# Routing of the last expert layer moved into the turns of the gated attention before it

## What was changed

The `norm` before `moe3` is taken off the list of parts, and with the logits, the choice, the ranks and the scatter it becomes part of `gated`. In turn b the norm of batch b-1 and the routing of batch b-2 are done; two more passes of the loop follow the four turns. VectorE writes the normalised rows into the scatter buffer `pack` directly, ScalarE copies them to their second place there. `pack` and the routing's buffers are placed behind those of the gated attention. The projection, the turned rows, the logits and the ranks share PSUM bank 7, so each waits for the reader of the one before. GpSimd's order is: three powers (the norm's reciprocal roots), 14 scatters, the fourth power, 18 scatters. `constants`, `place`, `tile_table` and the two halves of `choose` move unchanged but for the bank that they read; the tiles of `moe3` are as they were.

```diff
-                  ("kvg", 2), ("norm", 6), ("gated", 2), ("norm", 7), ("moe3", 0)]
+                  ("kvg", 2), ("norm", 6), ("gated", 2), ("moe3", 0)]
...
         def gated_tensor(pe, use, done):
...
                 if b > 0:
                     pe.wait_ge(g_oT_read.sem, g_oT_read.at(b - 1, READ))
+                    pe.wait_ge(m_hot, 2 * (b - 1) + 1)
...
+            def turn_rows(b):
+                pe.wait_ge(xn_ready, 7 * B + b + 1)
+                pe.wait_ge(g_oT_read.sem, g_oT_read.at(b, READ))
+                if b >= 1:
+                    pe.wait_ge(m_slot, b)
+                for t in range(T):
+                    ins_ = pe.transpose(bank(7)[:, t * P:t * P + P], pack[:, b * T + t, 0, 0:D], ident[:, :])
+                ins_.then_inc(xn_turned, 1)
+
+            def logits(b):
+                pe.wait_ge(xnT_ready, xnT_count(7) - B + b + 1)
+                for t in range(T):
+                    ins_ = pe.matmul(bank(7)[:, t * E:t * E + E], xnT[:, b * S + t * P:b * S + t * P + P],
+                                     mat("L3_ffn_gate_w", 0, E), start=True, stop=True)
+                ins_.then_inc(m_logits, 1)
+
+            def ranks(b):
+                pe.wait_ge(m_hot, 2 * b + 2)
+                if b + 1 < B:
+                    pe.wait_ge(g_oT_read.sem, g_oT_read.at(b + 1, READ))
...
-            for b in range(B):
+            for b in range(B + 2):
                 for s in range(SETS):
-                    scores(b, s)
-                    if s == 1 and b > 0:
+                    if b < B:
+                        scores(b, s)
+                    if s == 0 and b >= 2:
+                        logits(b - 2)
+                    if s == 1 and 1 <= b <= B:
                         av(b - 1, HG - 1)
-                    if s >= 3 and s % 2 == 1:
+                    if s == 2 and 1 <= b <= B:
+                        project(b - 1)
+                    if s >= 3 and s % 2 == 1 and b < B:
                         av(b, (s - 3) // 2)
-                    if s == 2 and b > 0:
-                        project(b - 1)
-            av(B - 1, HG - 1)
-            project(B - 1)
+                    if s == 5 and b >= 2:
+                        ranks(b - 2)
+                    if s == 6 and 1 <= b <= B:
+                        turn_rows(b - 1)
...
         def gated_scalar(act, step, use, done):
...
+            def copy_rows(b):
+                own = slice(b * T, b * T + T)
+                act.wait_ge(xn_turned, xnT_count(7) - B + b + 1)
+                act.copy(xnT[:, b * S:b * S + S], bank(7)).then_inc(xnT_ready, 1)
+                act.copy(pack[:, own, 1, 0:D], pack[:, own, 0, 0:D])
+
+            def gates_of(b):
+                own = slice(b * T, b * T + T)
+                act.wait_ge(m_gap, b + 1)
+                act.wait_ge(m_rows, 1)
+                act.activation(pack[:, own, :, D], gap3[:, own, :], ACT.Sigmoid).then_inc(m_packed, 1)
+
+            for b in range(B + 2):
                 for s in range(SETS):
...
+                    if b < B:
+                        sigmoids(b, s)
+                    if s == 3 and b >= 2:
+                        gates_of(b - 2)
+                    if s == 6 and 1 <= b <= B:
+                        copy_rows(b - 1)
...
         def gated_vector(dve, step, use, done):
...
+            constants()
+            for b in range(B + 2):
+                if b >= 2:
+                    largest(b - 2)
+                if 1 <= b <= B:
+                    copy_oT(b - 1)
+                if b >= 2:
+                    choose(b - 2)
+                if 1 <= b <= B:
+                    residual(b - 1)
+                    moments(b - 1)
+                if b >= 2:
+                    place(b - 2)
+                if 1 <= b <= B:
+                    scale(b - 1)
+            tile_table()
+
+        def gated_pool(pool, step, use, done):
...
+            power(0)
+            power(1)
+            power(2)
+            pool.wait_ge(m_filled, 16 * 2)
+            scatter(0, 0, 2 * T)
+            scatter(1, 0, 6)
+            power(3)
+            scatter(1, 6, 2 * T)
+            scatter(2, 0, 2 * T)
+            scatter(3, 0, 2 * T)
```

More of the change, by code:

```diff
@@ L164, in bank, with carve @@
             return psum[:, 512 * i:512 * (i + n)]
-        def carve(sizes):
-            at, out = 0, {}
+        def carve(sizes, at=0):
+            out = {}
             for name, n in sizes.items():
@@ L819, in flamingo_kernel @@
         SETS = HG * NG // 2
-        gw = carve({"kT": B * KC, "Kz": B * HG * KC, "vs": B * D, "Vz": B * H * 32, "qT": B * S,
-                    "sig": SETS * 2 * S, "oT": S, "x1": S})
+        gated_sizes = {"kT": B * KC, "Kz": B * HG * KC, "vs": B * D, "Vz": B * H * 32, "qT": B * S,
+                       "sig": SETS * 2 * S, "oT": S, "x1": S}
+        gw, GATED_SIZE = carve(gated_sizes), sum(gated_sizes.values())
         kT_g = gw["kT"].rearrange("p (b k) -> p b k", b=B)
@@ L914, in project @@
                 ins_.then_inc(g_av_out.sem, 1)
-            for b in range(B):
-                for s in range(SETS):
-                    scores(b, s)
-                    if s == 1 and b > 0:
+            ones = earlier[:, 1, 0:P]
+            def turn_rows(b):
[6 more added lines that the diff above has]
+                ins_.then_inc(xn_turned, 1)
@@ new lines, in logits @@
+            def logits(b):
[8 more added lines that the diff above has]
+                    pe.wait_ge(g_oT_read.sem, g_oT_read.at(b + 1, READ))
+                own = slice(b * T * E, (b + 1) * T * E)
+                pe.matmul(bank(7)[:, 0:T * E], tri3, sw3["both"][:, own], start=True, stop=False)
+                pe.matmul(bank(7)[:, 0:T * E], ones, sw3["past"][:, own], start=False, stop=True).then_inc(m_ranks, 1)
@@ L922, in gated_tensor @@
                         av(b, (s - 3) // 2)
-                    if s == 2 and b > 0:
-                        project(b - 1)
-            av(B - 1, HG - 1)
-            project(B - 1)
+                    if s == 5 and b >= 2:
+                        ranks(b - 2)
+                    if s == 6 and 1 <= b <= B:
+                        turn_rows(b - 1)
+            pe.matmul(bank(0)[0:1, 0:E], earlier[:, 1, 0:1], past3[:, NT, :], start=True, stop=True).then_inc(m_ranks, 1)
         def gated_scalar(act, step, use, done):
@@ L943, in gated_vector, with sigmoids @@
-        def gated_vector(dve, step, use, done):
-            for b in range(B):
+            def sigmoids(b, s):
+                act.wait_ge(g_scores.sem, g_scores.at(b, s + 1))
+                if b > 0:
+                    act.wait_ge(g_av_out.sem, g_av_out.at(b - 1, s // 2 + 1))
+                n = (b * SETS + s) % 3
+                act.activation(sig[0:KC, s, :, :], bank(2 * n, 2)[0:KC, :].rearrange("p (i q) -> p i q", i=2),
+                               ACT.Sigmoid).then_inc(g_sig.sem, 1)
@@ new lines, in gated_scalar, with constants, largest, choose @@
+            for b in range(B + 2):
+                for s in range(SETS):
+                    if b < B:
[4 more added lines that the diff above has]
+                        copy_rows(b - 1)
+        def gated_vector(dve, step, use, done):
+            def constants():
+                step.mark(dve.tensor_scalar(tri3, earlier[:, 0, 0:P], -1.0, 1.0, ALU.mult, ALU.add))
+                step.mark(dve.tensor_scalar(sw3["base"], slot_no[:, 0:E], float(S * B), -1.0, ALU.mult, ALU.add))
+                step.mark(dve.tensor_scalar(sw3["steps"], slot_no[:, 0:NT], float(P), None, ALU.mult))
+                step.mark(dve.tensor_tensor(sw3["upto"].rearrange("p (a b) -> p a b", a=E),
+                                            slot_no[:, 0:E].unsqueeze(2).to_broadcast([P, E, E]),
+                                            slot_no[:, 0:E].unsqueeze(1).to_broadcast([P, E, E]), ALU.is_ge))
+                step(dve.memset(past3[:, 0, :], 0.0))
+            def largest(b):
+                own = slice(b * T, b * T + T)
+                dve.wait_ge(m_logits, b + 1)
+                step(dve.tensor_tensor(lg3[:, own, :], bank(7)[:, 0:T * E].rearrange("p (n e) -> p n e", e=E),
+                                       row("L3_ffn_gate_b", 0, E).unsqueeze(1).to_broadcast([P, T, E]), ALU.add))
+                dve.sem_inc(m_hot, 1)
+                for n in range(b * T, b * T + T):
+                    step.mark(dve.max(top3[:, n, :], lg3[:, n, :]))
+                step.wait()
+            def choose(b):
+                own = slice(b * T, b * T + T)
+                for n in range(b * T, b * T + T):
+                    step.mark(dve.max_index(idx3[:, n, :], top3[:, n, :], lg3[:, n, :]))
+                step.mark(dve.tensor_tensor(gap3[:, own, 0], top3[:, own, 0], top3[:, own, 1], ALU.subtract))
+                dve.tensor_tensor(gap3[:, own, 1], top3[:, own, 1], top3[:, own, 0], ALU.subtract).then_inc(m_gap, 1)
+                step.wait()
+                step(dve.tensor_copy(idxf3[:, own, 0:2], idx3[:, own, 0:2]))
```

(141 more changed lines are left out.)

## The computation

```python
x = x + tanh(g_xattn[3]) * L3_xattn(layernorm(x), ctx, ctx)   # 16 heads, 77 keys: sigmoid(q k^T) v Wo
x = x + tanh(g_ffn[3])   * L3_ffn(layernorm(x))
# L3_ffn, for each row r of the normalised x:
#   logits = r @ gate_w + gate_b                  (8 experts)
#   top 2 of the logits, softmax over the two: weights w0, w1
#   out = w0 * expert[i0](r) + w1 * expert[i1](r), expert = w2 . gelu . w1 with biases
```

## The kernel as it stood

| | before |
|---|---|
| time, median of 3 runs | 1922.12 us (1918.55 to 1922.59) |
| the profiled execution's own time | 1919.17 us |
| its span | 1917.4 us |
| TensorE matmul busy | 1582.8 us (83%) |
| VectorE busy | 1074.7 us (56%) |
| ScalarE busy | 884.0 us (46%) |
| GpSimd busy | 534.9 us (28%) |
| chain that ended last, by engine | PE 69%, DVE 14%, POOL 6%, ACT 5%, issue 5% |

### Its profile

The page is one execution under the profiler, slowest core; times in us unless marked ns, Lnnn a source line. Parts: engine busy times, 40 slices in busy tenths (PEclk is TensorE's granted clock), DMA queues, the critical chain, the costliest instruction groups (busy, mean ns, idle before and its releaser), DMA issues.

```text
span 1917.4 us, 33801 instructions
## 1 busy us (share of the span) xinstructions
PE 1582.8 (83%) x12315; PEld 1115.6 (58%) x12315; DVE 1074.7 (56%) x2804; ACT 884.0 (46%) x2145; POOL 534.9 (28%) x681
## 2 busy tenths in 40 slices
PE   6766354999999999999788897676999999866196
PEld 4543143577677677677445676454666665523196
DVE  6946765566466466466377664895333333325255
ACT  5744411566466466366376455672222222154053
POOL 3231212243144144144312342871000000121643
PEclk8988655999999999999889998887999999977598
DMA  6695000000000000000000001323000000000123
GB/s 227 205 158 2 1 0 1 1 2 2 1 2 2 1 2 2 1 1 2 1 1 1 1 1 50 94 84 122 17 17 16 16 16 16 0 1 1 51 63 107
DMA packets 53858, 61.74 MB, mean 32 GB/s; under 512 B 22496, under 2 KB 44896, under 8 KB 52688
## 3 DMA queue, kind: packets, MB, share of 16 engines
q1 hardware_dynamic: 51440, 55.12, 12.0%
q0 software_dynamic: 2272, 4.69, 0.7%
HBM read 45.08 MB, written 14.72 MB: 31 GB/s over the span
## 4 chain that ended last, share of the span: by engine, by line
PE 69%; DVE 14%; POOL 6%; ACT 5%; issue 5%; DMA 1%; DVEq 0%; SPq 0%; POOLq 0%; ACTq 0%
PE psum L1351 8%; PE psum L1305 8%; PE psum L1312 6%; PE psum L2188 6%; PE psum L2177 6%; PE psum L2179 6%; PE psum L1279 3%; DVE xn L241 2%; PE psum L2387 2%; DVE junk L1137 2%; PE psum L2397 2%; PE psum L579 2%; ACT work L628 2%; PE psum L1319 2%; PE psum L1360 2%
## 5 line engine op out<-in xcount | busy, mean ns | idle before, releaser
L1256 POOL TENSOR_SCALAR work<-work 128x589 f32<-128x589 f32 x256 | 191.7, 763 | 390.5 <-DVE work L1461 390.5
L1456 DVE TENSOR_SCALAR_CACHE_REDUCE work<-psum 128x589 f32<-128x589 f32 x256 | 191.0, 766 | 111.7 <-PE psum L1305 111.7
L1405 ACT ACTIVATE work<-work 128x589 f32<-128x589 f32 x256 | 200.3, 790 | 50.6 <-DVE work L1456 50.1
L2212 ACT ACTIVATE work<-psum 128x512 f32<-128x512 f32 x128 | 76.5, 598 | 246.9 <-PE psum L2179 246.9
L1305 PE MATMUL psum<-work 64*128 64x384 f32 (+1 forms) x1024 | 161.9, 434 | 3.4 <-DVE work L1456 3.4
L2243 DVE TENSOR_TENSOR work<-work,psum 128x512 f32<-128x512 f32 x128 | 88.0, 688 | 133.4 <-ACT work L2212 133.1
L1351 PE MATMUL psum<-work 128*64 128x128 f32 (+1 forms) x2560 | 154.2, 275 | 0.7 <-DVE work L1467 0.4
L1351 PEld LDWEIGHTS psum<-work 128*64 128x64 f32 (+1 forms) x2560 | 138.8, 136 | 17.5 <-issue 16.1
L1413 ACT COPY work<-psum 128x512 f32<-128x512 f32 x192 | 100.1, 594 | 96.3 <-PE psum L1312 96.3
L1312 PE MATMUL psum<-ident,work 128*128 128x128 f32 x1024 | 139.1, 279 | 0.0
L2177 PE MATMUL psum<-xnT,work 128*128 128x512 f32 x256 | 132.3, 599 | 0.7 <-DVE work L2243 0.7
(11 more groups left out here) (407 smaller groups left out, 3204.7 us busy)
## 6 DMA issues: line engine op xcount, KB each, us to landing
work<-in_bias_dram SPq DMA_DIRECT2D x32, 616.0 KB, 3.8
slots<-filler SPq DMA_DIRECT2D x1, 8640.0 KB, 55.5
work<-in_experts_dram SPq DMA_DIRECT2D x8, 768.0 KB, 4.3
mats<-in_experts_dram SPq DMA_DIRECT2D x4, 1028.0 KB, 11.6
mats<-in_mats_dram SPq DMA_DIRECT2D x1, 2560.0 KB, 10.8
work<-slots SPq DMA_DIRECT2D x39, 65.0 KB, 1.9
mats<-in_mats_dram SPq DMA_DIRECT2D x1, 2048.0 KB, 11.3
work<-parts SPq DMA_DIRECT2D x4, 512.0 KB, 5.7
```

The lines of the kernel that those rows point to most:

```text
L1256: pool.tensor_scalar(probs, probs, rec_a[:, d % T, j:j + 1], 1.0, ALU.mult, ALU.mult)\
L1405: act.activation(pr_a[:, d % T, j, :], pr_a[:, d % T, j, :], ACT.Exp, scale=-1.0, bias=nm_a[:, d % T, j:j + 1], accum_out=sums_a[:, d % T, ...
L1456: dve.tensor_scalar(pr_a[:, d % T, j, :], psum[:, scores_at(j)], -1.0, None, ALU.mult, ALU.min, accum_out=nm_a[:, d % T, j:j + 1]).then_in ...
L2212: act.activation(sg[:, k % 2, :], bank(2 * (k % 2)), ACT.Silu).then_inc(e_act.sem, 1)
```

## On the chip

The edit hardly moved the run time (-0.34%).

| | before | after |
|---|---|---|
| time, median of 6 runs each | 1921.28 us (1918.55 to 1922.59) | 1913.63 us (1912.03 to 1914.48) |
| ratio to before | | 0.9966, 95% interval 0.9956 to 0.9976 |
| the profiled execution's own time, its span | 1919.17, 1917.4 us | 1912.77, 1910.9 us |
| first and last scatter into `slots` | 1772.4, 1812.0 us | 1763.7, 1807.9 us |
| first tile read back | 1815.3 us | 1811.2 us |

The account below looks back on a forecast made before the run. GpSimd's scatter queue was taken to set the end behind the attention. Starting it at 1750.7 instead of 1772.4 us gives 21.7, less 1.0 for a power: about 20.7 us gained, 1902 us predicted, range 1894 to 1910.

Parts of the forecast that it names:

- GpSimd's queue of 32 scatters: Behind the gated attention: scatters every 1.28 us, 1772.4 to 1812.0 us, set the end; the change starts them earlier, none cheaper.
- I estimate 14.5 us for the third and later turns, 11.5 for the second: Attention turns, 10.4 us before: TensorE waits for VectorE, turns rows, does two more sets and logits before the next chain.
- VectorE's chain: Per batch within a turn: attention-output copy, residual, norm and scaling, choice and placing, some 9 to 10 us.
- the 1.1 us put down for them: In each lengthened turn: TensorE's time to turn the rows after VectorE's chain, 1.1 us.
- it was to start at 1750.7 us: First scatter: third turn ends near 1739.8 us, GpSimd's third power falls about 11 us into the fourth.
- Routing of later batches stays ahead of it: During GpSimd's scatters: later batches' routing is ready in time, so the queue keeps 1.28 us per scatter.
- a power of 1.0: In the midst of GpSimd's scatter queue: one power, costing 1.0 us of the gain.
- the forecast 20.7: Whole kernel: gain of about 20.7 us, from scatters starting 21.7 us earlier less 1.0 us.
- The way to the other side that was named: Attention turns: stalls drop TensorE's clock, turns exceed 20 us, fourth power and later scatters wait; about 1926 us; slower 0.03.
- the 0.52 named there: End of the attention before the change: TensorE's clock, cited as the level stalls might cause within the turns.

## Review

### Why the prediction was right in direction and wrong in size

The main cause of the outcome: TensorE's clock fell from 1.00 to 0.50 at 1728 us, as the third turn of the attention began, and stayed there to the attention's end, which took back some 11 to 14 us of a gain of about 20. The same kernel with only the turned rows moved one set later, so that TensorE does not pause ahead of them and they part no sets of scores, kept the clock at 1.00 to about 1740 us and took 1900.79 us (0.9894 of before) where the change took 1913.63 (0.9966). With unread matmuls added to fill the new places instead, and every wait and every parted set still there, the clock stayed at 1.00 to the attention's end and the kernel took 1901.17 us (0.9908).

- Right: behind the attention the end is set by GpSimd's queue of 32 scatters, and starting it earlier is the gain. A scatter still takes 0.96 us and the read-back follows the last one by 3.3 us, before and after. Norm and routing left the path, but for the last batch's norm.
- The step that failed: "I estimate 14.5 us for the third and later turns, 11.5 for the second". The estimate added VectorE's chain to TensorE's work at full clock; the clock had no term in the sum. Measured from copy to copy of the attention's output, the third turn took 27.0 us, all of it at 0.50. With the clock held at 1.00 by unread matmuls it took 17.0 us, of which three of those matmuls are 2.6, so 14.5 was close for the high clock.
- The second turn was also mis-sized, and not by the clock: at 1.00 but for its last 0.6 us, it took 14.6 us where 11.5 were estimated. To the 10.4 us of a turn before the change come the turned rows (0.6; the 1.1 us put down for them had been read at a clock of 0.50), the pause ahead of them (0.6), the logits (1.0), and 1.8 us that the sum did not have: two sets of scores that follow each other directly run side by side, in 1.1 to 1.3 us for both; the turned rows and the logits part two such pairs, and each parted set takes 1.0 us.
- The effect on the queue: it was to start at 1750.7 us and started at 1763.7, 13.0 us later. The second turn gave 3.1 of them and the third 12.5; 2.6 came back, as the first scatter follows the third turn's end by 8.3 us where 10.9 were forecast. With the rows turned later the queue started at 1751.9, with the unread matmuls at 1754.0. That these lie so near the forecast is in part luck: the second turn was put too short and the stretch behind the third too long.
- "Routing of later batches stays ahead of it" held for the scatters but not for the norm: the queue stood 3.49 us for the input of the fourth power, as the fourth turn was late. First to last scatter took 44.2 us, where 39.6 and a power of 1.0 were forecast. 13.0 and 3.6 from the forecast 20.7 leave the 4.1 us by which the last scatter moved. The profiled span shrank by 2.4 us more than that, in the tiles: there TensorE left the low clock 5.4 us behind the first read-back, where it took 8.2 before the change (by the granted clock of 5 us windows). By an estimate from the two levels, 2.8 us less at half the clock are worth 1.4 us; the rest of the 2.4 is not traced.
- The way to the other side that was named, stalls that drop the clock, doubled turns, and a fourth power that holds up the queue, is what happened, but for later scatters that wait for routing: none did. The trace before shows where the 0.52 named there begins: the clock went to 0.50 at 1745.0 us, 1.3 us behind a pause of TensorE of 0.85 us and at the start of one of 0.81 us, so falls at short pauses were on view. The way was priced wrongly, at 1926 us: only the third turn and what of the fourth the queue does not hide count, and the earlier start still outweighed them.
- What sets the clock off was tested in the kernel before. One group of logits-like matmuls (128 rows by 8 columns, about 1 us) in its third turn, with no pause, took the clock to 0.50 and the time to 1939.61 us. One pause of 1.21 us in its second turn, with no work added, took it to 0.50 and the time to 1929.5 us. The Trainium skill, page "TensorE: Matmul & The Clock Gate", section "A second HAM failure mode: psum-queue depth-cycling", tells of a kernel of bf16 matmuls in which TensorE idled for short moments between groups of matmuls often enough for the clock to swing between its two levels. The run with the lone pause agrees in kind, but there a single pause of 1.21 us was followed by the fall; that matmuls without any idle between them can be followed by one too is shown by the other run.

What stays open is which of the two tips the clock at a given place; both tests are one execution each, and in both the addition also parted two sets of scores that otherwise run side by side. In the changed kernel the first logits passed at 1.00 once the pause was gone, and a pause of 0.68 us passed once the logits had a full matmul beside them, with runs from 1905 to 1917 us. The turned rows, the ranks and the parting of sets were not tried alone; sets parted by turned rows and logits with a full matmul beside each kept 1.00 throughout.

### What to carry to other kernels

A stage that runs at TensorE's high clock can lose it to the work moved into it, and this one, once at the low clock, stayed there for 20 us or more though TensorE was busy: price such a move at both clocks, and look for the pauses and the small matmuls that it adds. Move a dependent TensorE instruction to where its input is already there, even if it then runs later; that was worth some 13 us here for two changed lines. Do not place it between two instructions that run side by side: each such place cost about 1 us here, apart from the clock. Ahead of a long fixed queue, what counts is what delays its start (13.0 us here) and what it waits for in its midst (3.49 us).

### What was not expected of the hardware

- Added work paid: seven unread matmuls of 448 columns each made the changed kernel about 11 us faster in the ratio to before (0.9908 against 0.9966).
- Two sets of scores in direct sequence, on different rows of TensorE's array, took 1.10 us together; one alone took 1.08.
- After the change TensorE was busy throughout the windows from 1728 to 1735 us and from 1743 to 1760 us, at 0.50, and the clock did not rise; in the expert tiles it rose to 1.00 6.3 us behind the first matmul before the change and 3.5 us behind it after.
- After a lone pause of 1.21 us, in the kernel before, the clock came back near 1745 us, some 20 us after its fall, in a stage where other runs kept 0.50 to the end.
